# Delta-product attention plus experts on one core: new queue orders, the output moves issued by SyncE, and one of seven convolutions on GpSimd

**Trace summary.** One profiled execution on the slowest core, in us unless ns is written; L12 is line 12 of the kernel. 1 busy time (PEld: TensorE's weight loads), 2 busy tenths in 40 slices (PEclk: granted clock), 3 DMA queues, 4 the chain that ended last, 5 costly groups with the idle time before them and its releaser, 6 DMA issues. The chain is left out here.

```text
span 4956.3 us, 130457 instructions
## 1 busy us (share of the span) xinstructions
PE 4191.2 (85%) x47876; PEld 3757.1 (76%) x47876; DVE 3656.1 (74%) x10194; ACT 3277.9 (66%) x9028; POOL 1648.1 (33%) x1615
## 2 busy tenths in 40 slices
PE   2889888888888888988988889999988866599992
PEld 0888887778787777877887878888887745488882
DVE  6888887878887788878788778888888822344446
ACT  3778776777776677777777777777777711255552
POOL 3434333333333333333333333444433302200004
PEclk6999999999999999999899999999999988699996
DMA  6232232223222233222223222232233123366664
GB/s 235 68 95 72 65 79 74 79 61 89 79 69 65 62 76 72 70 70 86 63 65 86 70 69 82 76 93 66 72 78 83 49 85 119 120 239 233 228 232 140
DMA packets 307816, 485.00 MB, mean 98 GB/s; under 512 B 38784, under 2 KB 252800, under 8 KB 288384
## 3 DMA queue, kind: packets, MB, share of 16 engines
q1 hardware_dynamic: 249488, 432.84, 29.6%
q10 hardware_dynamic: 51568, 27.04, 1.8%
q0 software_dynamic: 6144, 16.79, 1.1%
HBM read 352.02 MB, written 107.75 MB: 93 GB/s over the span
## 5 line engine op out<-in xcount | busy, mean ns | idle before, releaser
L1087 DVE SCALAR_TENSOR_TENSOR conv_acc<-bank,conv_sb,conv_acc 128x256 f32<-128x256 f32 x2688 | 1270.3, 477 | 238.5 <-ACT conv_acc L898 225.3
L646 PE MATMUL bank<-x_cur,w_cur 128*128 128x259 f16 (+1 forms) x6144 | 891.9, 283 | 31.2 <-DVE v_rows L1075 26.3
L1279 POOL TENSOR_TENSOR squares<-kq_t 128x768 f32<-128x768 f32 x128 | 187.8, 1468 | 1868.6 <-ACT kq_t L909 1868.6
L956 ACT ACTIVATE invt<-bank 128x256 f16<-128x256 f32 x1280 | 512.0, 400 | 353.6 <-issue 324.1
L1146 DVE CAST_PREDICATED xs_lev<-mask,bank 128x256 f16<-128x256 uint16 x1536 | 657.1, 428 | 116.7 <-PE bank L710 104.5
L947 ACT ACTIVATE inv<-bank 128x256 f16<-128x256 f32 x1536 | 608.5, 396 | 133.6 <-PE bank L722 130.4
L646 PEld LDWEIGHTS bank<-x_cur,w_cur 128*128 128x128 f16 (+1 forms) x6144 | 570.3, 100 | 117.3 <-DVE v_rows L1075 27.2
L734 PE MATMUL bank<-invt,xs_lev 128*128 128x64 f16 x5120 | 370.2, 196 | 267.8 <-ACT invt L956 263.8
L734 PEld LDWEIGHTS bank<-invt,xs_lev 128*128 128x128 f16 x5120 | 284.1, 99 | 306.9 <-issue 288.6
L898 ACT ACTIVATE conv_acc<-bank,conv_sb 128x256 f32<-128x256 f32 x896 | 426.4, 476 | 132.8 <-PE bank L646 126.4
L778 PE MATMUL bank<-w_sol,k_rows 128*128 128x128 f32 x2048 | 477.8, 317 | 9.5 <-ACT w_sol L966 5.9
(11 more groups left out here) (241 smaller groups left out, 10698.5 us busy)
## 6 DMA issues: line engine op xcount, KB each, us to landing
w_cur<-w_parts_scratch SPq DMA_DIRECT2D x128, 1024.0 KB, 10.7
ew<-e_parts_scratch SPq DMA_DIRECT2D x117, 896.0 KB, 6.3
x_cur<-x_parts_scratch SPq DMA_DIRECT2D x128, 259.0 KB, 7.2
x_slots<-no_rows SPq DMA_DIRECT2D x128, 256.0 KB, 10.8
e_parts_scratch<-e_pair SPq DMA_DIRECT2D x96, 224.0 KB, 7.8
o_rows<-w_sol ACTq DMA_DIRECT2D x512, 32.0 KB, 5.0
y_scratch<-y_buf SPq DMA_DIRECT2D x128, 128.0 KB, 10.7
y_in<-y_scratch SPq DMA_DIRECT2D x32, 512.0 KB, 4.1
```

What stands on the lines that cost most here:

```text
L646: last = mm(bank[i % 2][:, 0:PW], w_cur[k.i % 2][:, wp, kt, c * P:(c + 1) * P].bitcast(BF16 if wp else F16), x_cur[k.i % 2][:, xp, kt, 0:P ...
L956: a(half(dst, l, 1), packed(halves(LEVTT), l), ACT.Copy).then_inc(tt_kept.sem, 1)
L1087: v.scalar_tensor_tensor(acc, bank[at % 2][:, i:i + TB], conv_sb[:, k.h, c, i:i + 1], acc, ALU.mult, ALU.add).then_inc(tap_step.sem if i < ...
```

**Timings so far.**

- median of 3 runs: 4964.96 us (4945.15 to 4970.04)
- profiled execution: 4958.13 us, span 4956.3 us, mean granted TensorE clock 0.93
- TensorE busy: 4191.2 us, 85%
- VectorE busy: 3656.1 us, 74%
- ScalarE busy: 3277.9 us, 66%
- GpSimd busy: 1648.1 us, 33%
- blocks of attention: 128, up to about 4000 us of the span
- a GpSimd tensor operation of 128x512 f32 (L1292): 1272 ns
- w_cur load on SyncE's queue, 1024 KB: 10.7 us from issue to landing
- one o_rows move, 32 KB, on ScalarE's queue: 5.0 us from issue to landing

**Reference program.**

```python
q = _short_conv(x @ Wq, conv_q)      # 8 heads x 128
k = _short_conv(x @ Wk, conv_k)      # 3 per head
v = _short_conv(x @ Wv, conv_v)      # 3 per head
beta = 2.0 * sigmoid(x @ Wb); g = -exp(A_log) * softplus(x @ Wa + dt_bias)
q = _l2norm(q) * d ** -0.5; k = _l2norm(k)
def step(S, inp):                    # one token; x has 2 rows of 2048 tokens
    S = S * exp(gt)
    for i in range(3):
        kS = einsum('bhd,bhde->bhe', ki, S)
        S = S + bi * (ki[..., None] * (vi - kS)[:, :, None, :])
    return (S, einsum('bhd,bhde->bhe', qt, S))
o = o * rsqrt(mean(o * o) + 1e-5) * rms_weight * silu(x @ Wg)
return o @ Wo
# _short_conv: silu(sum(xp[:, i:i + t, :] * w[:, i] for i in range(4)))
```

**Patch.** All five lists are put in a new order and the number of stages grows from 5 to 8. ScalarE no longer issues the four moves; SyncE does, ahead of the next load. Channel 6 (the last value channel) leaves VectorE: ScalarE copies its raw projection (259 columns) to SBUF, GpSimd forms tap 0 by a multiply and taps 1 to 3 by a multiply and an add each, ScalarE applies SiLU as before. The solutions get three buffers in place of two, the waits for keys, values and correction sit at the step that reads them, and the masks are read by a broadcast in place of four copies.

```diff
+ON_POOL = (6,)
+ON_DVE = tuple(c for c in CHANNELS[:7] if c not in ON_POOL)
+R_W = 3
+R_RAW = 2
+R_PACC = 2
+R_O = 2
-STAGES = 5
+STAGES = 8
...
 @block.sync
+def move_outputs(k):
+    done(sp, sol_kept, 7, k.n)
+    at_least(sp, scaled, k.n + 1 - R_O)
+    for c in range(4):
+        sp.dma_start(o_rows[k.i % R_O][c * CH:(c + 1) * CH], w_sol[k.i % R_W][96:128, c::4, :])\
+            .then_inc(moved[k.i % 2], 16)
...
+def body(k):
+    move_outputs(k[5])
+    load(k[0])
+    store(k[7])
+    pieces(k[4])
...
 @block.scalar
+def raw(c, k):
+    i = CHANNELS.index(c)
+    done(act, pool_tapped, *before(c, k, ON_POOL, R_RAW))
+    done(act, projected, c, k.n)
+    a(raw_in[turn_of(c, k, ON_POOL, R_RAW)][:], bank[i % 2][:, 0:PW], ACT.Copy).then_inc(raw_kept.sem, 1)
...
-def move_outputs(k):
-    done(act, sol_kept, 7, k.n)
-    at_least(act, scaled, k.n - 1)
-    for c in range(4):
-        act.dma_start(o_rows[k.i % 2][c * CH:(c + 1) * CH], w_sol[k.i % 2][96:128, c::4, :]).then_inc(moved[k.i % 2], 16)
...
 @block.gpsimd
+def tap(c, i, k):
+    acc, src = pool_acc[turn_of(c, k, ON_POOL, R_PACC)][:], raw_in[turn_of(c, k, ON_POOL, R_RAW)][:, i:i + TB]
+    if i == 0:
+        done(pool, silu_done, *before(c, k, ON_POOL, R_PACC))
+        done(pool, raw_kept, c, k.n)
+        nc.gpsimd.tensor_scalar(acc, src, conv_sb[:, k.h, c, 0:1], None, ALU.mult).then_inc(pool_step.sem, 1)
+        return
+    at = TAPS * len(ON_POOL) * k.n + TAPS * ON_POOL.index(c) + i
+    done(pool, pool_step, (c, i - 1), k.n)
+    nc.gpsimd.tensor_scalar(tap_now[:], src, conv_sb[:, k.h, c, i:i + 1], None, ALU.mult).then_inc(scaled_tap, 1)
+    pool.wait_ge(scaled_tap, at - at // TAPS)
+    tt(acc, tap_now[:], acc, ALU.add).then_inc(pool_step.sem if i < TAPS - 1 else pool_tapped.sem, 1)
```

More of the change, by code:

```diff
@@ L396, in build @@
             conv_acc = ring("conv_acc", 2, [P, TB], F32)
+            raw_in = ring("raw_in", R_RAW, [P, PW], F32)
+            pool_acc = ring("pool_acc", R_PACC, [P, TB], F32)
+            tap_now = sb("tap_now", [P, TB], F32)
+            scaled_tap = sem("scaled_tap")
             squares = ring("squares", R_SQ, [P, UN, NH, CH], F32)
@@ L462, in build @@
             projected = Count("projected", (
[L463 removed]
+                (4, 1), (5, 1), (6, 1), (7, 1), (1, 0), (2, 0), (3, 0), (0, 0)))
             rows_made = Count("rows_made", (
[L465 to L466 removed]
+                ("queries", 4), (("values", 0), 2), ("norms", 1), (("gram", 0), 1), (("gram", 1), 1),
@@ L470, in build @@
             tt_made = Count("tt_made", (
-                ((2, 0), 1), ((1, 1), 1), ((3, 0), 1), ((2, 1), 1), ((4, 0), 1), ((3, 1), 1), ((5, 0), 1), ((4, 1), 1),
-                ((6, 0), 1), (("residual", 0), 1), ("decays", 0), ((5, 1), 1), (("residual", 1), 1), ((6, 1), 1), ((1, 0), 0)))
+                ((3, 1), 2), ((5, 0), 2), ((4, 1), 2), ((6, 0), 2), (("residual", 0), 2), ("decays", 1), ((5, 1), 2),
+                (("residual", 1), 2), ((6, 1), 2), ((1, 0), 1), ((2, 0), 1), ((1, 1), 1), ((3, 0), 1), ((2, 1), 1),
@@ L482, in build @@
             tap0 = Count("tap0", (
-                (1, 0), (2, 0), (3, 0), (0, 0), (4, 0), (5, 0), (6, 0)))
+                (2, 1), (3, 1), (0, 1), (4, 1), (5, 1), (1, 0)))
+            raw_kept = Count("raw_kept", (
+                (6, 1),))
+            pool_step = Count("pool_step", (
+                ((6, 2), 1), ((6, 0), 0), ((6, 1), 0)))
+            pool_tapped = Count("pool_tapped", (
+                (6, 1),))
             silu_done = Count("silu_done", (
-                (6, 1), (1, 0), (2, 0), (3, 0), (0, 0), (4, 0), (5, 0)))
+                (1, 1), (2, 1), (6, 2), (3, 1), (0, 1), (4, 1), (5, 1)))
@@ L489, in build @@
             tt_kept = Count("tt_kept", (
-                ((2, 0), 1), ((1, 1), 1), ((3, 0), 1), ((2, 1), 1), ((4, 0), 1), ((3, 1), 1), ((5, 0), 1), ((4, 1), 1),
-                ((6, 0), 1), (("residual", 0), 1), ("decays", 0), ((5, 1), 1), (("residual", 1), 1), ((6, 1), 1), ((1, 0), 0)))
+                (("residual", 1), 3), ((6, 1), 3), ((1, 0), 2), ((2, 0), 2), ((1, 1), 2), ((3, 0), 2), ((2, 1), 2),
+                ((4, 0), 2), ((3, 1), 2), ((5, 0), 2), ((4, 1), 2), ((6, 0), 2), (("residual", 0), 2), ("decays", 1),
@@ L503, in build @@
-                (("gram", 0), 0), (("gram", 1), 0), (("values", 1), 1)))
+                ("outputs", 5), (("keys", 1), 2), ("queries", 4), (("values", 0), 2), ("norms", 1), (("gram", 0), 1),
+                (("gram", 1), 1), (("values", 1), 2), (("keys", 0), 1)))
             small_step = Count("small_step", (
-                ("reciprocal", 0), ("scales", 0)))
+                ("reciprocal", 1), ("scales", 1)))
             x_kept = Count("x_kept", (
-                (("fix", 1), 2), ((1, 1), 1), ((3, 0), 1), ((2, 1), 1), ((4, 0), 1), ((3, 1), 1), ((5, 0), 1), ((4, 1), 1),
@@ L545, in run_bodies, with turn_of, before @@
                 for i in range(NIT + STAGES - 1):
-                    body(*blocks(i))
+                    body(blocks(i))
+            def turn_of(c, k, among, ring):
+                return (k.n * len(among) + among.index(c)) % ring
+            def before(c, k, among, ring):
+                j = among.index(c) - ring
+                return among[j % len(among)], k.n + j // len(among)
             def halves(b):
@@ L559, in _ @@
                 def _(sp):
[L560 to L566, removed]
@@ L579, in load_next, with load @@
[L579 to L586, removed]
+                    clear_rows = x_slots.rearrange("(a b) d -> a (b d)", b=2)
+                    @at_stage
+                    def load(k):
+                        b = k.i % (B * H) // H
+                        done(sp, projected, 7, k.n - 2)
+                        sp.dma_start(x_cur[k.i % 2][:, :, :, 0:PW].rearrange("p a b c -> p (a b) c"),
+                                     x_dram.rearrange("p (a c) -> p a c", a=2 * KT)[:, :, b * XW + k.tb * TB:b * XW + k.tb * TB + PW])\
+                            .then_inc(loaded[k.i % 2], 16)
+                        sp.dma_start(w_cur[k.i % 2][:].rearrange("p a b c -> p (a b c)"), w_dram[k.h]).then_inc(loaded[k.i % 2], 16)
@@ new lines, in move_outputs, with store @@
+                    @at_stage
+                    def move_outputs(k):
[4 more added lines that the diff above has]
+                                .then_inc(moved[k.i % 2], 16)
+                    @at_stage
+                    def store(k):
+                        sp.dma_start(clear_rows[k.n * P:(k.n + 1) * P, :], no_rows[:]).then_inc(cleared, 16)
+                        done(sp, rows_kept, "outputs", k.n)
+                        sp.dma_start(y_dram[k.n], y_buf[k.i % 2][:]).then_inc(stored[k.i % 2], 16)
@@ L605, in store_piece, with pieces @@
                                      e_pair[c % 2][:]).then_inc(e_out[c % 2], 16)
[L607 to L622, removed]
+                    @at_stage
+                    def pieces(k):
+                        e, c = k.tb, k.i % (B * H)
+                        if c < 12:
+                            load_piece(e, c)
+                        if 2 <= c <= 13:
+                            store_piece(e, c - 2)
+                    def body(k):
[3 more added lines that the diff above has]
+                        pieces(k[4])
+                    run_bodies(body)
                     for i in range(2):
@@ L636, in project @@
                             pe.wait_ge(loaded[k.i % 2], 32 * (k.turn(2) + 1))
[L637 to L640, removed]
-                        else:
-                            at_least(pe, gate_done, k.n)
+                        if i == 1:
+                            at_least(pe, gate_done, k.n)
+                        else:
+                            last, n = (CHANNELS[i - 2], k.n) if i else (CHANNELS[6], k.n - 1)
+                            done(pe, raw_kept if last in ON_POOL else tapped, last, n)
                         first = True
@@ L776, in update @@
                     def update(c, k):
+                        if c % 4 == 0:
+                            done(pe, rows_kept, ("keys", c // 4), k.n)
                         done(pe, sol_kept, c, k.n)
-                        mm(chain(k), k_rows[k.i % R_ROWS][:, c], w_sol[k.i % 2][:, c], start=True, stop=True).then_inc(upd_made.sem, 1)
+                        mm(chain(k), k_rows[k.i % R_ROWS][:, c], w_sol[k.i % R_W][:, c], start=True, stop=True).then_inc(upd_made.sem, 1)
                     @at_stage
@@ new lines, in body @@
+                    def body(k):
+                        project(4, k[1])
+                        solve(4, k[3])
+                        level_t(3, 1, k[2])
+                        level_x(5, 0, k[2])
+                        level_tt(3, 1, k[2])
+                        from_state(0, k[2])
+                        update(4, k[3])
+                        norms_q(k[4])
+                        level_t(5, 0, k[2])
+                        level_tt(5, 0, k[2])
+                        level_x(4, 1, k[2])
```

(236 more changed lines are left out.)

316 lines of the change are left out of this document (55 added, 261 removed).

**Predicted.** TensorE was taken to bound the attention loop. 4965 - 512 (4.0 us a block over 128 blocks) + 100 (new waits) = about 4550 us, 8 times in 10 between 4390 and 4750.

**Effect.** Faster: a run takes 10.4% less time than it did.

The changed kernel takes 4440.99 us (median of 4 runs, 4438.15 to 4457.8), against 4961.89 us of the kernel before in the same comparison: a ratio of 0.8961, 95% interval 0.8929 to 0.8994. The profiled span fell from 4956.3 to 4438.1 us, by 518.2 us. TensorE's busy time gave 198.9 us of it (4191.2 to 3992.3) and its idle time the other 319.3 us.

The account below looks back on a forecast made before the run.

Parts of the forecast that it names:

- The cause: Attention loop: ScalarE issues the four moves itself, three hold its queue 3.42 us, its next copy starts 2.5 us late.
- second gap: TensorE's 1.3 us a block behind ScalarE's wait for the moved rows; 0.8 of it was counted as gained.
- The sum: Whole kernel: 4965 - 512 + 100 = about 4550 us.
- The gaps: TensorE's idle time in the attention loop, 3.6 us a block; 2.0 and 0.8 us of it were to go.
- first gap: TensorE's 2.0 us a block standing for ScalarE's late copy; all of it was to go.
- The clock: TensorE in the attention loop: with fewer gaps the granted clock rises from 0.93, for 1.2 us a block.
- The new waits: Mutual waits between the five lists of the loop give back about 0.8 us a block, 100 us.
- The rival: SyncE's queueing or GpSimd's chain opens a gap over 4 us a block, about 5050 us; chance of slower 0.08.
- GpSimd's chain: GpSimd's list gains seven operations of about 0.65 us, 4.5 us a block, and might delay channel 6 and the splits.

Follow-up runs that it names:

- the old order with both parts: The kernel before in its old order, with the moves issued by SyncE and channel 6 convolved on GpSimd: 4427.69 us, ratio 0.8963.

**Why the prediction was right, and where it was off.**

**The cause was named rightly: ScalarE issued its own DMAs.** In the kernel before, the four moves of a block held ScalarE's in-order list, its next copy came 2.5 us late, and TensorE stood 2.0 us a block for that copy. A second gap of 1.3 us a block lay behind ScalarE's wait for the moved rows. With only this issuing given to SyncE and everything else left in the old order, the kernel took 4435.8 us, a ratio of 0.8972 (0.8920 to 0.9023); the whole change took 4441.0 us, a ratio of 0.8961 (0.8929 to 0.8994). With the issuing put back on ScalarE in the changed kernel, it took 4755.9 us, and TensorE again waited 88.2 us in 1000 behind ScalarE's "issue". The main cause of the 518 us is that ScalarE no longer issues the four moves. The run with this one step changed also put the moves ahead of the load, and they landed in 1.9 us in place of 4.9; how much of the second gap closed by that and how much by the engine was not tried apart. The Trainium skill, in "DMA: Bandwidth & Descriptors", section "Issuing engines are not separate DMA queues", says that spreading DMAs over engines saves only the sequencer's time to start them, "usually small relative to the DMA itself". The trace agrees that the sequencer's time is what counts, and not that it is small: one move held the issuing queue for at least 0.59 us, and landed 1.9 us after its issue with the moves alone on SyncE.

**The sum: 410 us were forecast to go, 518 went.** The forecast was 4550 us (4390 to 4750), 3.2 us a block net of what new waits would cost. Over the whole span, for 128 blocks, the terms compare as follows:

| us a block | forecast | measured |
|---|---|---|
| old gaps of TensorE closed | 2.8 | 3.0 |
| new waits of TensorE | -0.8 | -0.5 |
| less busy time, by the clock | 1.2 | 1.55 |
| sum | 3.2 | 4.05 |

**The gaps.** TensorE's idle time fell by 319.3 us, 2.5 us a block. The new waits described below cost 0.5 us of it, so 3.0 us of the old gaps closed. The first gap closed as forecast. Of the second the forecast left 0.5 us standing; nothing of it is left, as ScalarE never waits for the moved rows between 2000 and 3000 us. The size was helped by luck: from 2000 to 3000 us the kernel before was at its slowest, and there 2.9 us of idle time and 2.3 us of busy time went, 5.2 us a block, which times 128 would be 670 us. The turning of the first and of the last block's outputs on TensorE gives 29.8 us a block over the whole loop (from 218.5 to 4000.5 us in 127 blocks) and 25.8 us in the changed kernel (212.8 to 3483.6). Terms that were too small for that stretch were nearly right for the whole.

**The clock: 1.2 us a block were forecast, 1.55 came, by a little the largest miss of the three terms.** TensorE's busy time fell by 198.9 us for the same 47,876 matmuls, 1.55 us a block, nearly all of it in the attention loop. The forecast took a stretch at a granted clock of 0.97 as its mark, where TensorE's work a block was 26.0 us in place of 27.4, and counted 1.2 us of the 1.4; the loop of the changed kernel runs at 0.99 to 1.00. The Trainium skill, in "TensorE: Matmul & The Clock Gate", section "HAM oscillation — how this bites in real kernels", describes waits of TensorE that lower its clock for the work that follows. The trace agrees: the same four matmuls took 0.28 us before an idle time of 3.07 us and 0.40 us soon after it, in a stretch with a granted clock of 0.53.

**The new waits: 0.8 us a block were forecast, 0.5 came, at one place.** The prediction said that five lists in a new order, with VectorE nearly full and more work on GpSimd, would make TensorE wait anew. They did. In the changed kernel TensorE waits 124 times for the outputs that GpSimd scales, 68.6 us over the span; in the kernel before it waited once, 5.7 us. In GpSimd's list tap 2 of channel 6 stands just ahead of the scaling, 1.7 us of work that the kernel before has on VectorE. With channel 6 back on VectorE this wait was 4.2 us, once, and in the old order with both parts 5.6 us, once; but TensorE waits elsewhere in the first of these and all lists differ in the second, so they point at GpSimd's chain in the new order without proving it. The other waits that were feared did not come, although VectorE was 91%, ScalarE 89% and GpSimd 68% busy: TensorE is idle 28.3 us in 38.75 blocks, 0.73 us a block in all. With the moves alone VectorE was even 96% busy and TensorE idle only 18.7 us in 1000. A busy share of a neighbour is not a wait.

**The rival came about in a small part.** The prediction's slow case was that moves and loads queue behind each other, or that GpSimd's chain delays channel 6, for over 4 us a block. GpSimd's chain was mis-sized: seven operations of 0.65 us were forecast, 4.5 us, and they take 5.9 us, 0.93 us for a multiply by a column and 0.73 us for an add. No wait of TensorE for channel 6 itself appears; only the 0.5 us a block at the scaled outputs reached TensorE. The moves did land late, 3.9 us after their issue, and nothing waited for them.

**What the prediction did not see: the two other parts of the change bring nothing here.** It put the gain on the moves and gave no gain of its own to the channel. Channel 6 on GpSimd in the old order, with the moves still on ScalarE and the load no longer waiting for that channel's last tap, took 4753.8 us, 184 us less than before; added to the moves it gave 4427.7 us, against 4435.8 with the moves alone, within the intervals. Both parts remove idle time of the same engine, and the moves alone remove nearly all of it: at 97% to 98% busy and full clock TensorE's own 25.1 to 25.4 us of work a block are the floor as far as these runs show, and three kernels, in two orders and with VectorE between 91% and 96% busy, all end between 4428 and 4447 us. In the new order channel 6 can't simply go back to VectorE: there, with its taps between the systems and the first level, TensorE waited 1.7 us a block and the kernel took 4671.5 us. Which of its edits closed most of the second gap in the 184 us run (TensorE's wait fell from 43.0 to 4.9 us in 1000) stays open: the load's earlier issue, the later SiLU and the three taps fewer were not tried apart.

**What to carry to other kernels.**

Look for "issue" as what ended an idle time on a computing engine: if a DMA issue on the same queue stands beside it in the timeline, that engine pays for starting transfers, and everything that waits for it pays too. Give issues to an engine that computes nothing, and issue small, awaited moves when that queue has not just issued large transfers, or let their reader stand many steps later. When the engine that bounds the loop is above 97% busy at full clock, taking work off its neighbours has little left to give. Test the parts of a change one by one: here one step carried all of it.

**What the runs showed of the hardware that was not expected.**

- One issue of a 32 KB move between partitions holds the issuing queue for at least 0.59 us, on ScalarE as on SyncE. Single ones took up to 1.57 us on ScalarE in the kernel before and up to 1.62 us on SyncE in the changed kernel (2000 to 3000 us). In the kernel before three took 3.42, 2.37 and 2.05 us in three blocks in a row. What makes some slow stays open: the first of these began 0.6 us before SyncE's issue of the y store ended, but on SyncE, with no move issued by ScalarE, four took 2.59 us in one block and 3.08 us in another.
- When the same move lands depends on what was issued before it (medians, 2000 to 3000 us; distances from one block each). On SyncE's queue it took 1.9 us with no other issue on that queue for some 15 to 20 us before it, and 3.9 us right behind the y store and expert pieces and 7.4 us behind the start of the 1.3 MB load. On ScalarE's queue it took 4.9 us when it came 4.4 us behind the load's start on SyncE's, and 3.4 us when it came 6.9 us behind.
- On GpSimd a 128x256 f32 multiply by one scalar a partition took 926 ns, and a multiply of the two-tensor form at that size 613 to 615 ns: the operation with one tensor input is the slower one. VectorE's fused multiply and add of the same size, with PSUM as a source, took 478 ns.
